# Second-level sums of a signature kernel a quarter at a time over ten steps, with result-free products in two waits of TensorE

### What is the reference?

```python
dx = jnp.transpose(x[:, 1:] - x[:, :-1], (1, 0, 2))   # 63 steps in time
def step(levels, v):
    e = [v]
    for k in range(1, 4):
        e.append(_outer(e[-1], v) / (k + 1))
    new = []
    for k in range(4):
        acc = levels[k] + e[k]
        for i in range(k):
            acc = acc + _outer(levels[i], e[k - 1 - i])
        new.append(acc)
    return tuple(new), jnp.concatenate(new, axis=-1)
_, sigs = jax.lax.scan(step, init, dx)
h = jnp.transpose(sigs, (1, 0, 2)) @ W.T + b
# then: h + attention(layernorm(h)); h + mixture of 8 experts(layernorm(h))
```

### What was edited?

VectorE's E2 of the quarters 1, 2 and 3 (tiles 8 to 15, 16 to 23, 24 to 31) follow its steps 0, 3 and 7; E3 follows steps 1, 4 and 8; TensorE's `level2` follows its steps 1, 4 and 8; the sums stand inside VectorE's steps 2, 5 and 9. GpSimd's first A2T of tiles 8 to 31, one operation before, is three, after its steps 0, 3 and 7. All sums over time go to the bank PS[6], which the product for H shares. Twelve steps are written out on every engine that takes part, so the loads and splits of the experts' W1 begin at step 10 (load) and 12 (split), not at 4 and 6. In step 0 TensorE runs 10 products without a result before its wait for Wl and 8 before its wait for WT.

```diff
-        psS = [PS[n][0:TOK, :] for n in (7, 7, 5, 5)]
+        psS = PS[6][0:TOK, :]
+        OPENED = 6
+        AT_STEP = {1: (0, 1, 1), 2: (3, 4, 4), 3: (7, 8, 8)}
...
-            run_steps(sp, step, extra=load_w1)
+            run_steps(sp, step, extra=load_w1, first=OPENED - 1)
...
-            second_horner(slice(8, NT))
...
-            for k in range(6):
+            for k in range(2 * OPENED):
+                if k == 6:
+                    pool.wait_ge(a2_ready, 4)
                 step(k, k % 2)
+                for q in (1, 2, 3):
+                    if k == AT_STEP[q][0]:
+                        second_horner(slice(8 * q, 8 * q + 8))
...
-            second_level(1)
-            second_level(2)
...
+                for q in (1, 2, 3):
+                    if isinstance(k, int) and k == AT_STEP[q][2] + 1:
+                        sums(q, 0)
+                        sums(q, 1)
...
-                if k == 0:
-                    first_horner(1)
-                    sums(1, 0)
-                    sums(1, 1)
-                    second_level(3)
-                if k == 1:
-                    first_horner(2)
-                    sums(2, 0)
-                    sums(2, 1)
-                    first_horner(3)
-                    sums(3, 0)
-                    sums(3, 1)
-                    dve.wait_ge(a2_ready, 8)
+                for q in (1, 2, 3):
+                    if k == AT_STEP[q][0]:
+                        second_level(q)
+                    if k == AT_STEP[q][1]:
+                        first_horner(q)
...
                 pe.wait_ge(e2_ready, q + 1)
-                pe.matmul(psS[q], before, E2[:, 8 * q:8 * q + 8].rearrange("p t a b -> p (t a b)"),
+                if q:
+                    pe.wait_ge(h_ready, AT_STEP[q][2])
+                pe.matmul(psS, before, E2[:, 8 * q:8 * q + 8].rearrange("p t a b -> p (t a b)"),
                           start=True, stop=True).then_inc(s2_done, 1)
...
+                    if opening and n in (9, 13):
+                        keep_busy(pe, 10 if n == 9 else 8, PS[7][:, :], Wh[:, 0, 0])
                     if opening and n == 9:
                         pe.wait_ge(w_lo_pool, BY_POOL)
                         pe.wait_ge(w_lo_dve, NCH - BY_POOL)
...
                     pe.wait_ge(z_ready, k)
+                    for q in (1, 2, 3):
+                        if isinstance(k, int) and k == AT_STEP[q][2] + 1:
+                            pe.wait_ge(a2_ready, 2 * q + 2)
...
-            run_steps(pe, step, after={0: second_levels, 1: last_level})
+            run_steps(pe, step, after={AT_STEP[q][2]: functools.partial(level2, q) for q in (1, 2, 3)}, first=OPENED)
```

More of the change, by code:

```diff
@@ L4 @@
 from contextlib import ExitStack
+import functools
 import numpy as np
@@ L252, in run_steps @@
             if extra:
+                assert first + E <= 15
                 with eng.Fori(first, first + E) as j:
@@ L301, in load_w1 @@
             def load_w1(j, u):
-                n = (j - 2) * 2 + u
+                n = (j - OPENED + 1) * 2 + u
                 sp.wait_ge(w1_lo, n + 1)
-                sp.dma_start(WRW[:, u], w13[:, bass.ds(j - 2, 1), I * u:I * u + I].rearrange("p e i -> p (e i)")).then_inc(w1_in[u], 16)
-            run_steps(sp, step, extra=load_w1)
+                sp.dma_start(WRW[:, u], w13[:, bass.ds(j - OPENED + 1, 1), I * u:I * u + I].rearrange("p e i -> p (e i)")).then_inc(w1_in[u], 16)
+            run_steps(sp, step, extra=load_w1, first=OPENED - 1)
             for u in range(2):
@@ L372, in w1_low @@
             def w1_low(j, u):
-                pool.wait_ge(w1_hi, (j - 3) * 2 + u + 1)
-                pool.tensor_tensor(W1l[:, bass.ds(j - 3, 1), I * u:I * u + I].rearrange("p e i -> p (e i)"), WRW[:, u],
-                                   W1h[:, bass.ds(j - 3, 1), I * u:I * u + I].rearrange("p e i -> p (e i)").bitcast(f32),
+                pool.wait_ge(w1_hi, (j - OPENED) * 2 + u + 1)
+                pool.tensor_tensor(W1l[:, bass.ds(j - OPENED, 1), I * u:I * u + I].rearrange("p e i -> p (e i)"), WRW[:, u],
+                                   W1h[:, bass.ds(j - OPENED, 1), I * u:I * u + I].rearrange("p e i -> p (e i)").bitcast(f32),
                                    ALU.subtract).then_inc(w1_lo, 1)
             freed = [None, None]
-            for k in range(6):
+            for k in range(2 * OPENED):
+                if k == 6:
+                    pool.wait_ge(a2_ready, 4)
                 step(k, k % 2)
+                for q in (1, 2, 3):
+                    if k == AT_STEP[q][0]:
+                        second_horner(slice(8 * q, 8 * q + 8))
                 if k == 1:
                     shared_low()
-                if k == 3:
-                    pool.wait_ge(a2_ready, 8)
-            with pool.Fori(3, 3 + E) as j:
+            pool.wait_ge(a2_ready, 8)
+            with pool.Fori(OPENED, OPENED + E) as j:
                 freed[:] = ((j - 1) * 16, j * 16)
@@ L389, in _ @@
                     w1_low(j, u)
-            with pool.Fori(3 + E, 15) as j:
+            with pool.Fori(OPENED + E, 15) as j:
                 freed[:] = ((j - 1) * 16, j * 16)
@@ L461, in w1_high @@
             def w1_high(j, u):
-                act.wait_ge(w1_in[u], (j - 3) * 16 + 16)
-                act.activation(W1h[:, bass.ds(j - 3, 1), I * u:I * u + I].rearrange("p e i -> p (e i)"), WRW[:, u],
+                act.wait_ge(w1_in[u], (j - OPENED) * 16 + 16)
+                act.activation(W1h[:, bass.ds(j - OPENED, 1), I * u:I * u + I].rearrange("p e i -> p (e i)"), WRW[:, u],
                                ACT.Copy).then_inc(w1_hi, 1)
-            run_steps(act, step, after={1: shared_high, 3: lambda: act.wait_ge(a2_ready, 8)}, extra=w1_high, first=3)
+            run_steps(act, step, after={1: shared_high, 6: lambda: act.wait_ge(a2_ready, 4), 11: lambda: act.wait_ge(a2_ready, 8)},
+                      extra=w1_high, first=OPENED)
             act.wait_ge(bn_ready, 1)
@@ L485, in sums @@
                 dve.wait_ge(s2_done, q + 1)
-                s2 = psS[q].rearrange("p (t c) -> p t c", t=8)
+                s2 = psS.rearrange("p (t c) -> p t c", t=8)
                 if which == 0:
@@ L490, in sums @@
                     a2 = A2T[:, ts].rearrange("p t a b -> p t (a b)")
-                    dve.wait_ge(a2t_ready, 1 if q == 0 else 2)
+                    dve.wait_ge(a2t_ready, q + 1)
                     dve.tensor_tensor(a2, s2, a2, ALU.add).then_inc(a2_ready, 1)
@@ L565, in step @@
                 if on(k + 2, 0, NT):
+                    if isinstance(k, int) and k == 6:
+                        dve.wait_ge(a2_ready, 3)
                     increments(k + 2)
@@ L604, in _ @@
             dve.wait_ge(small_in, 80)
-            for k in range(4):
+            for k in range(2 * OPENED):
                 step(k, k % 2)
-                if k == 0:
-                    first_horner(1)
-                    sums(1, 0)
-                    sums(1, 1)
-                    second_level(3)
-                if k == 1:
-                    first_horner(2)
-                    sums(2, 0)
-                    sums(2, 1)
-                    first_horner(3)
-                    sums(3, 0)
-                    sums(3, 1)
-                    dve.wait_ge(a2_ready, 8)
-            with dve.Fori(2, 15) as j:
-                L.loop(2, j, 18)
+                for q in (1, 2, 3):
[3 more added lines that the diff above has]
+                        first_horner(q)
+            dve.wait_ge(a2_ready, 8)
+            with dve.Fori(OPENED, 15) as j:
+                L.loop(OPENED, j, 18)
                 stored[0] = (j - 1) * 48
@@ L624, in _ @@
                 step(j * 2 + 1, 1)
-            L.end(13)
+            L.end(15 - OPENED)
             for k in range(30, NT + 3):
@@ L715, in step @@
                 if on(k - 2, 0, NT):
-                    if isinstance(k, int) and k == 2:
-                        pe.wait_ge(a2_ready, 8)
                     pe.wait_ge(qs_ready, k - 1)
@@ L722, in step @@
                 if on(k - 1, 0, NT):
-                    if isinstance(k, int) and k == 1:
-                        pe.wait_ge(a2_ready, 4)
                     pe.wait_ge(xn_ready, k)
```

### What did one profiled run look like?

How to read it: one execution, slowest core, us unless ns; L and a number is a source line. 1 busy time by engine, 2 the same in 40 slices (tenths; PEclk the granted TensorE clock), 3 DMA queues, 4 the chain that set the end, 5 groups by cost and what they waited for, 6 DMA issues and landing times. The chain is left out here.

```text
span 617.4 us, 14493 instructions
## 1 busy us (share of the span) xinstructions
PE 574.9 (93%) x4386; PEld 473.0 (77%) x4386; DVE 458.5 (74%) x1248; ACT 253.9 (41%) x626; POOL 252.8 (41%) x266
## 2 busy tenths in 40 slices
PE   2698999999999999999999999999999799999993
PEld 0476888888888888888666777878787688888882
DVE  6969889999999998787675878887788564444441
ACT  3422333333333332232033564655556555555551
POOL 3923325544555443331013346454653343333332
PEclk9788999999999999999999999999999999999998
DMA  8401466655666644455555734333321323222210
GB/s 290 54 1 50 136 200 208 197 182 175 183 200 208 192 148 141 152 169 174 181 123 132 169 82 122 102 95 95 85 55 36 85 72 85 74 62 78 62 33 1
DMA packets 108752, 75.43 MB, mean 122 GB/s; under 512 B 48112, under 2 KB 103063, under 8 KB 108704
## 3 DMA queue, kind: packets, MB, share of 16 engines
q1 hardware_dynamic: 103212, 68.00, 38.7%
q0 software_dynamic: 3296, 6.27, 3.2%
q10 hardware_dynamic: 2196, 0.53, 0.5%
HBM read 25.99 MB, written 49.33 MB: 122 GB/s over the span
## 5 line engine op out<-in xcount | busy, mean ns | idle before, releaser
L1235 DVE SCALAR_TENSOR_TENSOR P<-PSC,QN 128x1024 f32<-128x1024 f32 x64 | 75.2, 1217 | 13.4 <-PE PSC L1405 13.4
L551 DVE SCALAR_TENSOR_TENSOR Z<-PSC,Vt,Z 126x128 f32<-126x128 f32 x224 | 78.6, 351 | 8.4 <-PE PSC L679 0.6
L679 PE MATMUL PSC<-Wh,Ah 128*126 128x512 f32 x256 | 79.2, 432 | 0.0
L679 PE MATMUL PSC<-Wl,Ah 128*126 128x512 f32 x256 | 71.7, 402 | 2.7 <-DVE Wl L515 2.7
L339 POOL TENSOR_TENSOR INCl<-INC,INCh 126x512 fp32r<-126x512 f32 x31 | 40.1, 1293 | 78.5 <-ACT INCh L415 78.5
L679 PE MATMUL PSC<-Wh,Al 128*126 128x512 f32 x256 | 70.7, 398 | 0.0
L791 POOL DMA_INDIRECT out_h<-LC,KVH x39 | 38.0, 974 | 70.5 <-DVE LC L830 70.0
L679 PEld LDWEIGHTS PSC<-Wl,Ah 128*126 128x126 f32 x256 | 48.6, 190 | 15.2 <-issue 3.1
L848 PE MATMUL PSC<-W1h,IM 128*128 x156 | 58.7, 416 | 1.0 <-issue 0.9
L679 PEld LDWEIGHTS PSC<-Wh,Al 128*126 128x126 f32 x256 | 48.6, 190 | 12.3
L455 ACT ACTIVATE XT<-PS 128x126 f32<-128x126 f32 x32 | 8.9, 278 | 107.4 <-PE PS L727 107.4
(11 more groups left out here) (224 smaller groups left out, 1332.1 us busy)
## 6 DMA issues: line engine op xcount, KB each, us to landing
routed<-nobody SPq DMA_DIRECT2D x30, 1170.0 KB, 5.2
KVH<-routed SPq DMA_DIRECT2D x39, 130.0 KB, 2.2
IM<-v_pad SPq DMA_DIRECT2D x124, 36.0 KB
WRW<-in_w SPq DMA_DIRECT2D x16, 256.0 KB, 3.1
R<-h_rows SPq DMA_DIRECT2D x16, 129.9 KB
W1l<-in_wsig SPq DMA_DIRECT2D x4, 512.0 KB, 8.2
W<-in_w SPq DMA_DIRECT2D x8, 256.0 KB
q_raw<-QS SPq DMA_DIRECT2D x32, 63.0 KB
```

Source lines behind the costliest of these rows:

```text
L551: ins = dve.scalar_tensor_tensor(Z[:, u], psU[h][:, d], sc, Z[:, u], ALU.mult, ALU.add)
L679: ins = pe.matmul(out, a, w, start=(n == 0), stop=(n == len(turn) - 1))
L1235: dve.scalar_tensor_tensor(P[:, b], psC[u], 0.0, QN[:, g % 2, b:b + 1].broadcast_to([128, DK, SP]), ALU.max, ALU.mult).then_inc(p_ready, 1)
```

### How long did it take before?

| | us |
|---|---|
| median of three runs | 615.45 |
| profiled execution, span | 617.4 |
| TensorE busy (products) | 574.9 (93%) |
| VectorE busy | 458.5 (74%) |
| ScalarE busy | 253.9 (41%) |
| GpSimd busy | 252.8 (41%) |

### What happened to the run time?

The kernel now needs 1.1% less time.

The changed kernel takes 609.02 us (median of 6 runs, 607.7 to 610.12) against 615.32 us (6 runs, 613.81 to 617.75). The ratio is 0.9887, 95% interval 0.9863 to 0.9911. That is faster by 1.13%, or 7.0 us by the ratio and 6.3 us by the medians; the forecast was 8.

A forecast was written before the change was run, and what follows sets the result against it. The prediction saw TensorE's opening held by late operands, then a half-speed clock. Step 3 beginning 10 us sooner, less 1.1 us for second-level products and 1 us for VectorE, gave net 8 us: 607.5 us, range 604 to 612.

The forecast's parts named there:

- the forecast was 8: Whole kernel: net 8 us saved, from step 3 beginning 10 us sooner less 1.1 and 1 us in later steps.
- WT was slowed by GpSimd's A2T: Opening, VectorE: WT takes 3.85 us beside GpSimd's A2T, about 2 us without it, so is there near 26.4.
- what keeps the clock: Step 0, TensorE: ten added products fill the 2.65 us wait for Wl; eight more take 2 us at the second wait.
- TensorE goes on at 27.3: Step 0, after the wait for WT: TensorE continues at about 27.3 instead of 28.27, at full clock.
- 2.75 us of waiting for the sums of tiles 8 to 31: After step 1, TensorE: its 2.75 us wait for these sums goes away.
- 10 foreseen: Start of step 3, TensorE: near 49.3 instead of 59.47, 10 us sooner.
- 1.1 us for two second-level products: Later steps, TensorE: two more second-level products fall there and give 1.1 us back.
- 1 us for VectorE: Steps, VectorE: 0.7 to 2 us extra each about fits 1.14 us idle time and slack; 1 us allowed.
- moved loads and splits of W1: Later steps: the moved W1 loads and splits stay off TensorE's path.
- about 0.55: TensorE: one second-level product takes 1.1 us at half clock, so about 0.55 us at full clock.

### Why the prediction came out nearly right, and what it had wrong

**The main cause.** The gain comes from spreading the second levels of tiles 8 to 31 over ten steps, and not from the result-free products (matrix products whose output nobody reads): with these left out, the changed kernel took 608.0 us against its 609.02 and 615.01 before, and with them alone the kernel before took 613.46. In the first stage, from the first product of step 0 to the last H, the profiled executions give 286.4 us before and 278.5 after, 7.9 less, and two further kernels divide it:

- with the quarters on VectorE and TensorE alone, GpSimd's A2T of tiles 8 to 31 (a term of the fourth level) left as one operation, and no result-free products: 281.2, 5.2 less than before (that kernel took 611.7 us against 615.67)
- with A2T in quarters too: 278.7, 2.6 less again
- with the 18 result-free products too: 278.5, 0.2 less again

By place in the stage: 22.64 - 17.19 = 5.45 us came up to the first product for H, 13.32 - 8.82 = 4.50 from there to the second one, and 2.0 were given back in the later steps. Of the 7.9, and of the 5.2, about 1.0 belongs to the execution of the kernel before and not to the change, as told below.

**GpSimd's A2T and VectorE's WT.** The prediction said that WT was slowed by GpSimd's A2T and would take about 2 us without it. The cause was right, the size was off: WT took 1.21 us and was there at 25.00. With A2T put back as one operation, the rest of the change left in, the kernel took 612.46 us and the stage 281.8, 3.3 us more. Moving that operation alone, in the kernel before, took 3.0 us off the way to the first product for H; that kernel took 614.17 us against 615.67. The traces show how they collide: VectorE's operation ended 1.08 us after GpSimd's in each of the five cases looked at (A2T 27.14 and WT 28.22 before; TOP 24.74 and WT 25.82 with A2T moved; A2T 24.72 and Wl 25.80, TOP 26.72 and WT 27.80 with A2T whole; TOP 22.79 and Wl 23.87 in the changed kernel; TOP is GpSimd's term for a coming tile). A 2.05 us operation beside it and one of 3.81 us left the same 1.08. That is waiting, not sharing. The Trainium skill says the same in "SBUF — State Buffer", section "SBUF: two separate sides": "The shared pair is an exclusive lock, not a bandwidth split"; a VectorE operation with two SBUF inputs contends for it with a GpSimd operation that reads SBUF, and who comes second waits for the whole instruction. The trace agrees, with those 1.08 us. The last of the five cases also says that in the changed kernel Wl still waits for TOP in this way, and TensorE for Wl.

**The result-free products.** The prediction took them for what keeps the clock, and wrote that TensorE goes on at 27.3 "and at full clock". The step that failed is the worth this gave them: with all 18 left out, the stage was only 0.2 us longer. They do keep the clock in the changed kernel: the granted clock from 25 to 30 us was 1.00 with them and 0.66 without. But without them it was back at 1.00 from 30 us on, where before the change it had stood at 0.50 and 0.53 (the lower of the two levels, 1.2 GHz of 2.4, nearly throughout) for 10 us, with TensorE waiting for Wl and again for WT. And the eight products ahead of step 0's last product with WT ran from 25.01 to 27.01 us although WT was there at 25.00: with these eight alone left out, the clock stayed at 1.00 and the stage was 1.2 us shorter (277.3). So the ten ahead of the wait for Wl gained 1.4 us (278.7 with none, 277.3 with the ten), the eight cost 1.2, and they nearly cancel (278.5 with all 18). That the forecast came near all the same is in part luck: the full clock that it laid to these products came nearly as soon without them. In the kernel before, the same 18 brought the first product for H 2.5 us forward (22.64 to 20.13). There the ten ended 0.73 us before Wl was ready, and TensorE still waited 0.64 us for WT behind the eight. But a late operand is not enough: with the quarters and A2T whole, 3.04 us of waiting were left after the ten, the clock fell to 0.66, the eight ran until 30.50 us though WT was there at 27.80, and the kernel without any of the 18 had the shorter stage, 281.2 against 281.8.

**The wait after step 1.** The prediction removed 2.75 us of waiting for the sums of tiles 8 to 31. That was right: all five kernels with the quarters went from the first to the second product for H in 8.82 us, with A2T whole or in pieces, with result-free products or without. Two kernels that kept the old order, one with the 18 result-free products added and one with A2T moved, took 11.84 and 11.88 us, 3.0 more, and the profiled execution of the kernel before 13.32, since its clock fell once more behind the wait (0.84 and 0.82 from 45 to 55 us).

**The price in the later steps.** Step 3 began 9.6 us sooner after the first product than before (31.45 against 41.08), as against 10 foreseen. For what follows the prediction allowed 1.1 us for two second-level products and 1 us for VectorE, 2.1 in all; 9.6 - 7.9 = 1.7 were given back. From one product for H to the next takes 8.45 us, but 9.30 where a quarter's second-level product falls in (60.76 to 70.06, and again from 95.40 to 104.70), and twice 0.85 is the 1.7. So the moved loads and splits of W1 cost the stage nothing that can be seen, as the prediction had it. The step behind the first quarter took 8.77, 0.3 more, all of it ahead of step 3; counted from the second product for H on, that makes the 2.0 above.

**From the stage to the kernel.** The stage gave 7.9 us as forecast (8), the kernel 6.3 by its medians and 7.0 by the ratio. Part of this is likely the execution that was profiled before the change. Its extra clock fall did not appear in the two old-order kernels named above: from the first product for H to the last H they took 262.8 us each, it took 263.8, so the fall cost it 1.0 us, and without it the stage would have gained 6.9. Timed figures lie 1.7 to 1.9 us above the spans here, so its 617.4 us stand for about 619.2 (an estimate), above all six timed runs (613.81 to 617.75). The rest of the kernel, from the last H to the end of the span, took 309.0 to 309.8 us in four of the eight profiled executions and 311.8 to 313.3 in the others, among them those of the kernel before (617.4 - 304.8 = 312.6) and of the changed one (607.8 - 296.0 = 311.8, with the clock at 0.79 and 0.52 from 475 to 485 us). Both groups hold kernels with and without the result-free products and with and without the quarters, so neither explains it alone; its cause stays open.

### What carries over to other kernels?

Before filling TensorE's waits with products that have no result, look for what makes the operand late. Here it was in part a GpSimd operation for later tiles that stood beside VectorE's operation for the first tile; with it moved away and the second levels spread, the 18 filling products were worth 0.2 us. Place them only where they end shortly before the operand comes: ten that did so gained 1.4 us, and eight ahead of an operand that was already there cost 1.2. Work for later tiles that is done in one block at the start can be spread over the steps when each step has idle time; count what each piece then adds to the engine that bounds the step (0.85 us here, where the prediction had about 0.55).

### What did the runs show of the hardware that was not expected?

- A VectorE operation of two SBUF inputs that met a GpSimd operation ended 1.08 us after it, five times out of five, and alone the 73x1024 one took 1.21 us. So the time of such an operation in a profile (1.21, 2.08, 2.09 and 3.85 us for the same work) says how long GpSimd still had to run, not how much work it is.
- The same 2.75 us wait of TensorE for the sums was followed by a lower clock in the profiled kernel before (0.84 and 0.82 from 45 to 55 us), but not in the kernel before with only the result-free products added, nor with only A2T moved (1.00 in both stretches). What decides it stays open.
